# W1 of the expert layer gathered from its f32 rows with the cast on the way, and the block's bias picked on VectorE

**Profiler page.** The page is one execution under the profiler, slowest core; times in us unless marked ns, Lnnn a source line. Parts: engine busy times, 40 slices in busy tenths (PEclk is TensorE's granted clock), DMA queues, the critical chain, the costliest instruction groups (busy, mean ns, idle before and its releaser), DMA issues.

```text
span 2200.7 us, 28451 instructions; the slowest of 8 cores (2120.7 to 2200.7 us)
## 1 busy us (share of the span) xinstructions
PE 1684.7 (77%) x8177; PEld 751.3 (34%) x8177; DVE 884.3 (40%) x2108; ACT 744.9 (34%) x1587; POOL 405.7 (18%) x401
## 2 busy tenths in 40 slices
PE   1399588889889889898764442899989999888960
PEld 0244233322111111111122111565665566555630
DVE  4533663243554646546445556121212211111118
ACT  0000026666656556565411111222222222121214
POOL 1000010000000000000001113444445444434210
PEclk9999775555555555555566555899999999989985
DMA  9619849999999980000263324664837356226186
GB/s 176 128 20 115 96 65 111 110 111 110 108 110 109 110 94 1 1 1 1 70 226 116 126 102 158 183 194 119 293 59 211 108 134 211 41 47 206 26 231 266
DMA packets 115939, 258.74 MB, mean 118 GB/s; under 512 B 22984, under 2 KB 64440, under 8 KB 106576
## 3 DMA queue, kind: packets, MB, share of 16 engines
q0 software_dynamic: 97504, 187.81, 50.0%
q1 hardware_dynamic: 18288, 69.10, 9.2%
HBM read 391.18 MB, written 125.70 MB: 235 GB/s over the span
## 4 chain that ended last, share of the span: by engine, by line
PE 73%; DVE 9%; issue 5%; DVEq 4%; DMA 3%; ACT 3%; another core or an unknown queue 1%; ACTq 1%; SPq 0%; POOL 0%; POOLq 0%
PE ps L642 16%; PE ps L548 14%; PE ps L661 14%; PE ps L533 13%; PE ps L484 5%; PE ps L607 4%; PE ps L500 3%; DMA xpp<-x 2%; DVE recf_s L927 2%; ACT slabs L705 2%; PE ps L515 1%; PE ps L620 1%; DVE x1t L986 1%; ACT hid L757 1%
## 5 line engine op out<-in xcount | busy, mean ns | idle before, releaser
L705 ACT ACTIVATE slabs<-ps,alibi_s 128x512 bf16<-128x512 f32 (+2 forms) x896 | 451.8, 553 | 488.5 <-PE ps L533 487.3
L642 PE MATMUL ps<-zT,ring 128*128 128x256 bf16 x2944 | 350.2, 280 | 62.9 <-ACT hid L757 46.2
L548 PE MATMUL ps<-slabs,vgD 128*65 128x512 bf16 (+2 forms) x836 | 335.2, 496 | 53.9 <-DVE slabs L959 53.7
L533 PE MATMUL ps<-qT,kT 64*128 64x512 bf16 (+2 forms) x896 | 329.8, 455 | 47.8 <-ACT slabs L705 40.6
L757 ACT ACTIVATE hid<-ps,b1g 128x256 bf16<-128x256 f32 x368 | 173.0, 474 | 559.2 <-PE ps L642 514.1
L661 PE MATMUL ps<-ring,hid 128*128 128x512 bf16 x1472 | 321.4, 379 | 2.4 <-ACT hid L757 0.9
L642 PEld LDWEIGHTS ps<-zT,ring 128*128 128x128 bf16 x2944 | 274.9, 99 | 139.3 <-issue 77.1
L959 DVE TENSOR_TENSOR slabs<-slabs,masks_s 128x512 bf16<-128x512 bf16 (+2 forms) x256 | 95.4, 383 | 323.6 <-ACT slabs L705 319.9
L927 DVE RECIPROCAL recf_s<-ps 1x512 f32<-1x512 f32 (+2 forms) x96 | 219.1, 2283 | 8.2 <-PE ps L548 5.8
L1071 DVE TENSOR_SCALAR zT<-ps,lgb_s 128x256 bf16<-128x256 bf16 x184 | 60.7, 401 | 392.3 <-PE ps L620 392.3
L533 PEld LDWEIGHTS ps<-qT,kT 64*128 64x128 bf16 x896 | 79.9, 100 | 368.2 <-issue 359.0
(11 more groups left out here) (157 smaller groups left out, 1079.2 us busy)
## 6 DMA issues: line engine op xcount, KB each, us to landing
w1d<-W POOLq DMA_DIRECT2D x32, 1024.0 KB, 38.3
w2d<-W POOLq DMA_DIRECT2D x32, 1024.0 KB, 38.3
xpp<-x SPq DMA_DIRECT2D x8, 1024.0 KB, 12.8
x0t<-x SPq DMA_DIRECT2D x16, 512.0 KB, 5.0
x1d<-x1t SPq DMA_DIRECT2D x16, 512.0 KB
accd<-accst SPq DMA_DIRECT2D x16, 512.0 KB, 3.0
x1T<-x1d SPq DMA_DIRECT2D x4, 2048.0 KB, 20.5
accT<-accd SPq DMA_DIRECT2D x8, 1024.0 KB, 12.9
```

The costliest lines, as they stand in the source:

```text
L533: e.matmul(PB[hp][:, 0:qw], lw, qT[r0:r0 + 64, pi * T + qs:pi * T + qs + qw], start=True, stop=True, tile_position=tile).then_inc(s_sc, 1)
L548: e.matmul(PB[2 + 2 * gpar + hp][0:mtop, 0:qw], stat, slabs[:, slot * 512:slot * 512 + qw], start=(k == 0), stop=(k == K - 1)).then_inc(s_ ...
L642: ins = e.matmul(PB[4 + fc % 2][:, 0:256], ring[slot][:, o:o + 128], zT[b % 2][:, cc * 256:(cc + 1) * 256], start=(cc == 0), stop=(cc == C ...
L705: e.activation(slabs[:, slot * 512:slot * 512 + qw], PB[hp][:, 0:qw], AF.Exp, bias=alibi_s[:, ac:ac + 1], scale=0.125).then_inc(s_ex, 1)
```

**Starting point.**

| what | value |
|---|---|
| time, median of 3 runs | 2215.62 us (2214.38 to 2284.18) |
| the profiled execution: its own time, and the span of the slowest core (core 1) | 2202.25 us, 2200.7 us |
| spans of the other cores, 0 to 7 without 1 | 2168.3, 2150.9, 2178.9, 2121.5, 2124.3, 2123.1, 2120.7 us |
| busy share: TensorE, VectorE, ScalarE, GpSimd | 77%, 40%, 34%, 18% |
| moved by q0 (GpSimd's queue) | 187.81 MB |
| read from and written to HBM | 391.18 MB, 125.70 MB |
| expert stage, from the first L642 to the last L661 | 1376.7 to 2126 us |

**Task.**

```
x: [2048, 1024] per core, 16 heads of 64, E = 8 experts, HF = 2048
x  = x + LN(Attention(LN(x)))                 # causal, with ALiBi bias
z  = LN(x) * g + b
top 2 of softmax(z @ rW + rb), weights w made to sum to 1
h_e = gelu(z @ W1[e] + b1[e])                 # W1 f32 [8, 1024, 2048]
o_e = h_e @ W2[e] + b2[e]                     # W2 f32 [8, 2048, 1024]
x  = x + LN(x + sum over the 2 experts of w_e * o_e)
```

**Change tried.** W1 is no longer cast in DRAM. `W1` is seen as 8192 rows of 2048 f32 values, and for each block GpSimd issues 8 indirect gathers, two for each ring chunk, that read 128 rows (1 MB of f32) and cast them to bf16 on the way (512 KB) into SBUF. The layout of W1 in the ring changes with it: a chunk holds two slices of 128 of the contraction dimension with all 2048 columns, so a block needs all four chunks from its first matmul. The four W1 gathers' chunks of block b+2 are released together at the end of block b's W1 matmuls. Block 0's W1 is loaded by GpSimd's queue after attention, cast on the way. The precast of W2 stays. The gather of the block's bias is dropped: the whole bias is in SBUF, and VectorE multiplies it with a one-hot of the expert and sums, once for each block.

```diff
-    w1d = nc.dram_tensor("w1d", [NTAB, 4096], BF16, kind="Internal").ap()
+    w1rows = W1.rearrange("e c f -> (e c) f")
...
-            for i in range(8):
-                if i < 4:
-                    e.wait_ge(s_pc[i], 32)
-                src = w1d if i < 4 else w2d
-                e.dma_start(out=ring[i][:, :], in_=chunk_view(src, i % 4)).then_inc(s_first[i], 16)
+            for i in range(4, 8):
+                e.wait_ge(s_pc[i - 4], 16)
+                e.dma_start(out=ring[i][:, :], in_=chunk_view(w2d, i - 4)).then_inc(s_first[i], 16)
...
-            if j < 4:
-                dst = chunk_view(w1d, e_ * NCH + j).rearrange("p (cc f) -> p cc f", cc=CCH)
-                src = W1[e_, :, j * 512:(j + 1) * 512].rearrange("(cc p) f -> p cc f", p=128)
...
-            if b >= 2:
-                e.wait_ge(s_gelu, 16 * (b - 1))
+
+        def gather_w1(e, b, i, last_row):
+            slot = ring_of(b, i)
+            for k in range(2):
+                j = 2 * i + k
+                e.indirect_dma_start(
+                    out=ring[slot][:, k * 2048:(k + 1) * 2048], out_offset=None, in_=w1rows[:, :],
+                    in_offset=bass.IndirectOffsetOnAxis(ap=widx1[:, b * CCH + j:b * CCH + j + 1],
+                                                        axis=0),
+                    bounds_check=last_row, oob_is_err=False).then_inc(s_ring[slot], 16)
...
-            e.indirect_dma_start(
-                out=b1g[b % 2][:, :], out_offset=None, in_=b1r[:, :],
-                in_offset=bass.IndirectOffsetOnAxis(ap=bidx[:, b:b + 1], axis=0)).then_inc(s_b1[b % 2], 16)
...
-            while n < E * 8:
+            while n < E * 4:
                 precast(e, n)
                 n += 1
+            e.wait_ge(s_ml, 2 * G)
+            for i in range(4):
+                e.dma_start(out=ring[i][:, :].rearrange("p (two f) -> p two f", two=2),
+                            in_=W1[0, i * 256:(i + 1) * 256, :].rearrange(
+                                "(two p) f -> p two f", p=128)).then_inc(s_first[i], 16)
...
                 if b + 2 < NB:
                     gather_z(e, b + 2)
+                    e.wait_ge(s_h, FCH * (b + 1))
                     for i in range(4):
-                        e.wait_ge(s_h, FCH * b + 4 * i + 4)
-                        gather_w(e, b + 2, i, last_row)
+                        gather_w1(e, b + 2, i, last_row1)
...
-                    if fc % 4 == 0:
-                        slot = ring_of(b, fc // 4)
-                        if b == 0:
-                            e.wait_ge(s_first[slot], 16)
-                        else:
-                            e.wait_ge(s_ring[slot], 16 * ((b + 1) // 2))
+                    if fc == 0:
+                        for i in range(4):
+                            slot = ring_of(b, i)
+                            if b == 0:
+                                e.wait_ge(s_first[slot], 16)
+                            else:
+                                e.wait_ge(s_ring[slot], 32 * ((b + 1) // 2))
...
                     for cc in range(CCH):
-                        o = cc * 512 + (fc % 4) * 128
-                        ins = e.matmul(PB[4 + fc % 2][:, 0:256], ring[slot][:, o:o + 128],
+                        o = (cc % 2) * 2048 + fc * 128
+                        ins = e.matmul(PB[4 + fc % 2][:, 0:256], ring[ring_of(b, cc // 2)][:, o:o + 128],
...
             for b in range(NB):
-                e.wait_ge(s_b1[b % 2], 16 * (b // 2 + 1))
+                e.wait_ge(s_b1, b + 1)
...
                 e.drain().then_inc(s_zTev, 1)
+
+                e.tensor_tensor(b1x[:, :].rearrange("p (f e) -> p f e", e=E),
+                                b1_s[:, :].rearrange("p (f e) -> p f e", e=E),
+                                bc_mid(ehot, b * E, (b + 1) * E, FCH), ALU.mult)
+                if b >= 2:
+                    e.wait_ge(s_gelu, 16 * (b - 1))
+                e.drain()
+                e.tensor_reduce(b1g[b % 2][:, :], b1x[:, :].rearrange("p (f e) -> p f e", e=E),
+                                AX, ALU.add).then_inc(s_b1, 1)
```

More of the change, by code:

```diff
@@ L26 @@
 RW = 160
-RT_COLS = 120
+RT_COLS = 128
 QW = [128, 128, 256, 256] + [512] * 12
@@ L87, in build_core_program @@
     lgb = nc.dram_tensor("lgb", [128, 2 * CCH], F32, kind="ExternalInput").ap()
-    b1r = nc.dram_tensor("b1r", [E * 128, FCH], F32, kind="ExternalInput").ap()
+    b1r = nc.dram_tensor("b1r", [128, FCH * E], F32, kind="ExternalInput").ap()
     rbc = nc.dram_tensor("rbc", [128, E], F32, kind="ExternalInput").ap()
@@ L189, in build_core_program @@
               nc.alloc_sbuf_tensor_at("zg1", [128, 2 * ZROW], I32, offset=zr_base + 8 * ZROW)]
+        b1_s = es.enter_context(nc.sbuf_tensor("b1_s", [128, FCH * E], F32))
+        b1x = es.enter_context(nc.sbuf_tensor("b1x", [128, FCH * E], F32))
+        ehot = es.enter_context(nc.sbuf_tensor("ehot", [128, NB * E], F32))
         b1g = [es.enter_context(nc.sbuf_tensor("b1g%d" % i, [128, FCH], F32)) for i in range(2)]
@@ L199, in build_core_program @@
         zidx = es.enter_context(nc.sbuf_tensor("zidx", [128, 2 * NB], I32))
+        widx1 = es.enter_context(nc.sbuf_tensor("widx1", [128, CCH * NB], I32))
         widx = es.enter_context(nc.sbuf_tensor("widx", [128, NCH * NB], I32))
-        bidx = es.enter_context(nc.sbuf_tensor("bidx", [128, NB], I32))
         tokI = es.enter_context(nc.sbuf_tensor("tokI", [128, 2 * NB], I32))
@@ L223, in build_core_program @@
         s_zg = [sem("s_zg0"), sem("s_zg1")]
-        s_b1 = [sem("s_b1g0"), sem("s_b1g1")]
+        s_b1 = sem("s_b1_of_block")
         s_first = [sem("s_first%d" % i) for i in range(8)]
@@ L286, in sp_program @@
                              (masks_s, masks_in), (ident_s, ident_in), (bcon_s, bcon_in),
-                             (tri_s, tri_in), (rtab_s, rtab_in), (idtab_s, idtab_in)):
+                             (tri_s, tri_in), (b1_s, b1r), (rtab_s, rtab_in), (idtab_s, idtab_in)):
                 e.dma_start(out=dst[:, :], in_=src[:, :]).then_inc(s_const, 16)
@@ L340, in precast @@
         def precast(e, n):
-            e_, j = n // 8, n % 8
+            e_, j = n // 4, n % 4
             if n >= 4:
                 e.wait_ge(s_pc[n % 4], 16 * (n // 4))
-            if j < 4:
-                dst = chunk_view(w1d, e_ * NCH + j).rearrange("p (cc f) -> p cc f", cc=CCH)
-                src = W1[e_, :, j * 512:(j + 1) * 512].rearrange("(cc p) f -> p cc f", p=128)
-            else:
-                dst = chunk_view(w2d, e_ * NCH + j - 4).rearrange("p (fc h) -> p fc h", fc=4)
-                src = W2[e_, (j - 4) * 512:(j - 3) * 512, :].rearrange("(fc p) h -> p fc h", p=128)
+            dst = chunk_view(w2d, n).rearrange("p (fc h) -> p fc h", fc=4)
+            src = W2[e_, j * 512:(j + 1) * 512, :].rearrange("(fc p) h -> p fc h", p=128)
             e.dma_start(out=dst, in_=src).then_inc(s_pc[n % 4], 16)
@@ L360, in gather_z, with gather_w2 @@
                                                         axis=0)).then_inc(s_zg[b % 2], 16)
-            if b >= 2:
-                e.wait_ge(s_gelu, 16 * (b - 1))
-            e.indirect_dma_start(
-                out=b1g[b % 2][:, :], out_offset=None, in_=b1r[:, :],
-                in_offset=bass.IndirectOffsetOnAxis(ap=bidx[:, b:b + 1], axis=0)).then_inc(s_b1[b % 2], 16)
[L367 to L370, removed]
-            e.indirect_dma_start(
-                out=ring[slot][:, :], out_offset=None, in_=src[:, :],
+        def gather_w1(e, b, i, last_row):
[7 more added lines that the diff above has]
+                    bounds_check=last_row, oob_is_err=False).then_inc(s_ring[slot], 16)
+        def gather_w2(e, b, i, last_row):
+            slot = ring_of(b, i)
+            j = i - NCH
+            e.indirect_dma_start(
+                out=ring[slot][:, :], out_offset=None, in_=w2d[:, :],
                 in_offset=bass.IndirectOffsetOnAxis(ap=widx[:, b * NCH + j:b * NCH + j + 1],
@@ L386, in pool_program @@
         def pool_program(e):
-            bound = e.alloc_register("last_row")
-            e.reg_mov(bound, NTAB - 1)
-            last_row = e.snap(bound)
+            bound1 = e.alloc_register("last_row1")
+            e.reg_mov(bound1, E * C - 1)
+            last_row1 = e.snap(bound1)
+            bound2 = e.alloc_register("last_row2")
+            e.reg_mov(bound2, NTAB - 1)
+            last_row2 = e.snap(bound2)
             e.dma_start(out=rW_s[:, :].rearrange("p (cc e) -> p cc e", cc=CCH),
@@ L421, in pool_program @@
             for i in range(4):
-                e.wait_ge(s_pc[i], 16 * (E * 2))
+                e.wait_ge(s_pc[i], 16 * E)
             e.wait_ge(s_tab, 1)
@@ L428, in pool_program @@
             for i in range(4):
-                gather_w(e, 1, i, last_row)
+                gather_w1(e, 1, i, last_row1)
             gather_z(e, 1)
             for i in range(4, 8):
-                gather_w(e, 1, i, last_row)
+                gather_w2(e, 1, i, last_row2)
             e.wait_ge(s_accst[0], 16 * (TC // 2))
```

(18 more changed lines are left out.)

**Effect.** Slower: a run takes 3.6% more time than it did.

The changed kernel takes 2276.04 us (median of 4 runs, 2271.16 to 2340.5) against 2215.0 us of the kernel before (2186.96 to 2284.18): ratio 1.036, 95% interval 1.029 to 1.044. It is slower. Some executions of most kernels here are slower still, with cores of one die late at a lower clock (up to 2326.65 us for the kernel before), and ratios and intervals leave these out. The profiled execution took 2271.5 us, the span of its slowest core 2269.9 us.

A forecast was written before the change was run, and what follows sets the result against it. TensorE was taken to set the expert stage's pace. Nothing was taken off for dropped precasts, and 10 us of W1 stalls were added to the kernel before (2215.0 us measured), giving 2225 us, 8 times in 10 between 2190 and 2275.

The forecast's parts named there:

- the adverse case that was given: Expert stage: gather casts only as fast as precasts (38.3 us), some pairs stall some 16 us; 2270 us; slower by over 2%: 0.27.
- Attention gains nothing from the dropped precasts: Attention, before the expert stage: TensorE did not wait for the 32 W1 precasts that go; nothing taken off.
- TensorE sets the pace of the expert stage: Expert stage: TensorE is busy 26.30 of 27 us even where the DMA engines are 96% busy.
- VectorE has room for the bias pick: Expert stage: the pick adds two small operations to a VectorE busy 4.52 of 27 us.
- A change of expert hides in the lead of 43 us: Expert stage: W1 of block b+2 is requested 43 us before it is needed, which hides one change of expert.
- The estimate of 26 us for 4 MB of cast W1: Expert stage, DMA time: 4 MB of W1 by cast gather takes about 26 us, 14 us more than before.
- The stall of 10 us: Expert stage: where both halves change expert in neighbouring blocks, a few pairs stall some us; 10 us added.
- "is not the limit": Expert stage: dropping the bias gather frees GpSimd, which was said not to be the limit.

**Why the prediction was wrong.**

The forecast was 2225 us, within 2% and between 2190 and 2275; measured were 2276 us, 3.6% slower.

The time came out beside the adverse case that was given, 2270 us if the cast gathers run no faster than the precasts and blocks then stall for W1. That this number is near is luck, for its mechanism is not what happened. One die of the chip runs behind the other, before the change and after it. On the quick die the changed kernel's blocks follow each other every 28.9 to 29.2 us, as before, so no block after the first waits for W1; and with W1 gathers that move nothing the kernel is about as slow, 2258.57 us.

What held:
- Attention gains nothing from the dropped precasts. The DMA engines fall idle six slices earlier, and the output projection begins at 1090.8 us where it began at 1087.8.
- On the quick die TensorE sets the pace of the expert stage, and VectorE has room for the bias pick. The changed kernel with the pick, and with four W1 gathers from a bf16 copy, takes 2181.47 us, no more than before. On the slow die TensorE does not set the pace: it stands idle 106.2 us before W1 matmuls.
- A change of expert hides in the lead of 43 us from the request for a block's W1 to its use. The estimate of 26 us for 4 MB of cast W1 is not contradicted: eight W1 gathers issued from 1372.0 to 1382.1 us and the rows queued behind them had landed by 1403.2 us, 31 us after the first issue. The stall of 10 us that was added for pairs of changes of expert did not come; on the quick die about 8 us came in the first block instead, where block 1's rows queue behind block 1's W1, and the stage begins some 7 us later, for a reason that is not known.

The step that failed is one clause: that GpSimd "is not the limit", said for the bias gather that goes, after which GpSimd's work was priced at nothing and the W1 gathers that come were not counted as work at all. The change takes away one bias gather of GpSimd's for each block and adds four W1 gathers, 16 indirect transfers instead of 13. On one die TensorE's sums come late in blocks in which GpSimd issues them, and the rows of the kernel before had shown a trace of it that was not read: its slowest core was 80 us behind the quickest of the other die at nearly the same mean clock, with 62.9 us of idle time before W1 matmuls where a core of the other die had 3.8.

The main cause of the outcome is that W1 comes in eight gathers for each block instead of four. The kernel before with each W1 gather cut in two, and nothing else, takes 2292.42 us, ratio 1.042 [1.029, 1.055], all of it on the slow die (2274 us; the quick die took 2124). The changed kernel with a bf16 source takes 2252.21 us (ratio 1.031) with eight W1 gathers for each block and 2181.47 us (0.993, on another chip) with four, bytes and layout alike. Leaving the W1 gathers out, where making them move nothing had not helped, gives back about 50 us.

By the medians of the profiled executions the slow die, which sets the time, took 80 us more than before, 2253.4 against 2173.6. The quick die lost 17 of them too (a bf16 source takes about 8 of them back, and so does gathering block 1's rows ahead of its W1), and the other 63 are the slow die's larger lag.

Not settled: by what path the transfers reach TensorE, and why on one die only. Their issue by GpSimd and their packets were never separated: of two runs that differ in their W1 gathers alone, the one with fewer gathers had fewer packets, and gathers that move nothing keep theirs (77248 packets in GpSimd's queue with the bytes and without). Without the W1 gathers, at 8 transfers for each block, the slow die still lags by 45 us, more than the 26 us with 12, so more than the number is in it. Also not shown is whether four f32 gathers of two rows each would cost what four bf16 gathers cost; it was not tried.

**What to carry to other kernels.**

Look at all cores before pricing a change: where one die runs behind the other in the same stage, its slowest core sets the time, and where it loses is found by comparing the two dies' rows, not from busy shares. A gather that moves nothing can still have a price, by its issue or by its packets; gathering 1 MB at once instead of 512 KB twice was worth about 4% of the time here. A change that doubles a group of GpSimd's transfers is better tried first on the old kernel, by splitting alone.

**What the runs showed of the hardware.**

- On one die TensorE's results can come later than the records of its matmuls end. The profile shows it as waits for "remote" (182.1 us before the reading of W2 sums on core 7) and as idle time of TensorE one phase later; the granted clock is 1.00 in these stretches, with falls to 0.50 after the gaps (1890 to 1900 us). In the last two blocks, where no gathers are issued, it is gone (29.0 us from W2 to W2).
- An indirect gather whose rows are all out of bounds moves no bytes and still puts its packets into the queue: 77248 packets with and without the bytes of W1 (158.29 and 128.96 MB).
- A granted clock between the two levels of 2.4 and 1.2 GHz also occurs. In the profiled execution with block 1's rows gathered ahead of its W1, die 0 had it (windows of core 0; busy us by engine, granted clock, DMA share, GB/s):

```profile
1500.00:1560.00 60.00, 59.69 (x337) 36.07 (x339) 12.17 (x31) 11.35 (x24) 33.38 (x32) 0.81 0.88 210
...
2000.00:2060.00 60.00, 59.65 (x379) 39.85 (x380) 11.55 (x31) 15.14 (x32) 26.59 (x26) 0.81 0.31 50
```

  TensorE is busy 59.7 of 60 us and core 0 took 2246.3 us, where it took 2130.6 in the next execution. The Trainium skill (TensorE: Matmul & The Clock Gate, "Seeing it yourself") tells of a current limiter that takes a whole die to 13/16 of the clock; 0.81 on all four cores of die 0 from 1440 to 1980 us agrees with it, though cores 2 and 3 were back at 1.00 from 2040 us while cores 0 and 1 stayed at 0.81. In other executions all four cores of die 0 ran the same stage at 1.00 (from 1440 to 2040 us in the kernel before with its W1 gathers cut in two), so what calls 0.81 up is not shown here. On the slow die of the changed kernel no longer stretch stands at 0.81, so whether the same limiter holds it back is not shown by any run here.
